# Paired 16-bit one-hots and a first batch finished ahead of the dense slots in an edge-sorting graph kernel

**Profile.** How to read it: one execution, slowest core, us unless ns; L and a number is a source line. 1 busy time by engine, 2 the same in 40 slices (tenths; PEclk the granted TensorE clock), 3 DMA queues, 4 the chain that set the end, 5 groups by cost and what they waited for, 6 DMA issues and landing times.

```text
span 2039.8 us, 30868 instructions
## 1 busy us (share of the span) xinstructions
PE 1583.7 (78%) x9081; PEld 1340.7 (66%) x9081; DVE 1300.2 (64%) x3067; ACT 888.2 (44%) x2606; POOL 1452.2 (71%) x1351
## 2 busy tenths in 40 slices
PE   3678888769888745269888888988897889889871
PEld 2466676668777644157777777777776668777751
DVE  8799999889988872144554554555454445554546
ACT  0566766657766553023333333333333333333323
POOL 4068878887888787677777777777777777777710
PEclk9988988879998867579999999999999999999975
DMA  2111110011111102343434343433434343443303
GB/s 86 57 44 45 45 45 27 6 44 45 45 45 45 44 6 65 60 105 103 106 103 103 103 106 103 103 103 103 103 101 103 100 106 105 103 104 103 101 24 126
DMA packets 206265, 156.60 MB, mean 77 GB/s; under 512 B 143354, under 2 KB 177676, under 8 KB 206092
## 3 DMA queue, kind: packets, MB, share of 16 engines
q0 software_dynamic: 55232, 113.59, 19.7%
q1 hardware_dynamic: 150860, 40.90, 9.1%
HBM read 139.76 MB, written 14.64 MB: 76 GB/s over the span
## 4 chain that ended last, share of the span: by engine, by line
POOL 30%; issue 13%; DMA 9%; DVE 2%; PE 2%; SPq 2%; ACT 1%; DVEq 0%; POOLq 0%; ACTq 0%
POOL arena L658 29%; DMA arena<-xn_rows,arena 9%; PE bank L1491 2%; SPq L546 1%; ACT side L1482 1%; POOL sorted_records L641 1%; DVE arena L1235 0%; DVE arena L1237 0%; DVE arena L1105 0%; DVE arena L1099 0%; SPq L551 0%; SPq L549 0%; DVE base L1277 0%; DVE arena L1242 0%; DVE arena L1234 0%
## 5 line engine op out<-in xcount | busy, mean ns | idle before, releaser
L1491 PE MATMUL bank<-arena 128*128 128x128 f32 (+3 forms) x6320 | 1148.7, 338 | 199.8 <-SPq L542 94.6
L1491 PEld LDWEIGHTS bank<-arena 128*128 128x128 f32 (+1 forms) x6320 | 981.0, 188 | 344.7 <-issue 204.2
L658 POOL DMA_INDIRECT arena<-xn_rows,arena x852 | 852.1, 1000 | 265.9 <-issue 244.3
L641 POOL DMA_INDIRECT sorted_records<-arena x448 | 574.7, 1283 | 203.0 <-issue 138.2
L1099 DVE SCALAR_TENSOR_TENSOR arena<-io,arena 128x320 bf16<-128x320 f32 (+1 forms) x204 | 98.4, 482 | 147.6 <-issue 44.0
L1105 DVE TENSOR_TENSOR arena<-arena 128x640 f32<-128x640 bf16 (+1 forms) x204 | 164.0, 804 | 30.2 <-DVE arena L1099 1.5
L1491 PE MATMUL bank<-arena,base 128*128 128x128 f32 (+3 forms) x766 | 136.8, 320 | 21.7 <-ACT base L1293 11.8
L1153 DVE CUSTOM_DVE_ANT_0 arena<-arena 128x256 f32<-128x256 f32 x98 | 37.8, 422 | 176.4 <-ACT arena L1415 176.4
L1491 PEld LDWEIGHTS bank<-arena,base 128*128 128x128 f32 (+2 forms) x766 | 128.0, 243 | 23.3 <-ACT base L1293 12.2
L1158 DVE SCALAR_TENSOR_TENSOR att_prod<-sg,att_neg 128x9 f32<-128x9 f32 x49 | 8.4, 171 | 202.9 <-ACT sg L1423 202.9
L1453 ACT ACTIVATE arena<-bank 128x256 f32<-128x256 f32 x49 | 18.8, 383 | 260.0 <-PE bank L1491 260.0
(11 more groups left out here) (304 smaller groups left out, 1955.8 us busy)
## 6 DMA issues: line engine op xcount, KB each, us to landing
arena<-xn_rows,arena POOLq DMA_INDIRECT x852
arena<-in_x SPq DMA_DIRECT2D x24, 512.0 KB, 4.0
sorted_records<-arena POOLq DMA_INDIRECT x448
xn_rows<-arena SPq DMA_DIRECT2D x12, 512.0 KB
arena<-xn_rows SPq DMA_DIRECT2D x12, 512.0 KB
out<-base SPq DMA_DIRECT2D x4, 1024.0 KB
arena<-in_L_ffn_w SPq DMA_DIRECT2D x2, 1024.0 KB, 6.3
arena<-sorted_records SPq DMA_DIRECT2D x54, 32.0 KB, 3.4
```

The costliest lines, as they stand in the source:

```text
L641: pool.indirect_dma_start(rec_dram, bass.IndirectOffsetOnAxis(ap=idx[0:PR, par, u:u + 1], axis=0), stage_rec[0:PR, par, u * 8:(u + 1) * 8] ...
L658: pool.indirect_dma_start(gring[:, c % GR, :], None, xn_dram, bass.IndirectOffsetOnAxis(ap=rring[:, c, 3:4].bitcast(I32), axis=0)).then_in ...
L1491: return pe.matmul(out_, lhsT, rhs, start=start, stop=stop, **kw)
```

**Timings so far.**

| what | value |
|---|---|
| time, median of 3 | 2040.97 us (2038.9 to 2041.8) |
| the profiled execution: time, span | 2041.57 us, 2039.8 us |
| busy: PE, DVE, ACT, POOL | 1583.7, 1300.2, 888.2, 1452.2 us |
| POOL scatters L641 / gathers L658, busy | 574.7 us in 448 / 852.1 us in 852 |
| DVE busy in 160 to 240 us / in 700 to 800 us | 77.91 of 80 / 56.18 of 100 us |
| granted PE clock in 80 to 700 / 800 to 860 us | 0.85 to 0.93 / 0.60 |
| first scatter of batch 0 | 112.12 us |
| DVE slot 0 begins (L721) / slot 1 begins (L842) | 56.15 us / 84.38 us |
| DVE idle in slot 0, before L829 | 8.49 us |
| free-word arithmetic L985 to L999 (slot 1, DVE) | 105.00 to 108.66 us |

**Computes.**

```python
xn = layernorm(x)                                  # x: 6250 x 256
low  = relu(segment_sum(w1[:, None] * (xn @ W_low)[dst],  src, 6250))   # 106250 edges
high = relu(segment_sum(w2[:, None] * (xn @ W_high)[dst], src, 6250))
mlp  = relu(xn @ W_mlp)
x = x + attention_mix(low, high, mlp) + linear_attention_block(xn)
x = x + ffn_on_top_half(layernorm(x))
```

**Change tried.** There are two parts. First, `one_hot` and `cells` no longer compare an operand that is broadcast along the innermost dimension. Each number is first copied twice side by side into a small bfloat16 tile, and the comparison runs over pairs, so that the innermost dimension of every operand is two neighbouring 16-bit elements. `cells` also compares with the bfloat16 ramp instead of the int32 one. Second, batch 0 is carried through to its addresses and its staged records before the slots begin, on VectorE, ScalarE and TensorE; the slots then skip its later parts. The subtraction for the bias moves to the front, the matmul that spreads the start table moves into slot 0 between two key and value products, `ranks(1)` moves to the end of slot 0 on TensorE, and `free_words` moves from slot 1 to slot 14.

```diff
+        twice = r1.take([P, BB, 2], BF16)
+        cell_twice = r1.take([P, BB, 2], BF16)
...
             def one_hot(g):
+                dve.tensor_copy(twice[:, :, :], bkt[:, ds(g * BB, BB)].unsqueeze(2).to_broadcast([P, BB, 2])).then_inc(S("twice_set"), 1)
...
+                dve.wait_ge(S("twice_set"), g + 1)
                 for s in range(GROUPS):
-                    ins = dve.tensor_tensor(oh[:, s * GS:(s + 1) * GS, :], bkt[:, ds(g * BB + s * GS, GS)].unsqueeze(2).to_broadcast([P, GS, NB]),
-                                            iota_b[:, 0:NB].unsqueeze(1).to_broadcast([P, GS, NB]), ALU.is_equal)
+                    t = slice(s * GS, (s + 1) * GS)
+                    ins = dve.tensor_tensor(oh[:, t, :].rearrange("p j (h e) -> p j h e", e=2),
+                                            twice[:, t, :].unsqueeze(2).to_broadcast([P, GS, NB // 2, 2]),
+                                            iota_b[:, 0:NB].rearrange("p (h e) -> p h e", e=2).unsqueeze(1).to_broadcast([P, GS, NB // 2, 2]),
+                                            ALU.is_equal)
...
             def cells(g):
-                dve.tensor_tensor(cell[:, :, :], gci[:, :].unsqueeze(2).to_broadcast([P, BB, GC]),
-                                  ramp[:, 0:GC].unsqueeze(1).to_broadcast([P, BB, GC]), ALU.is_equal).then_inc(S("cell_hot"), 1)
+                dve.tensor_copy(cell_twice[:, :, :], gci[:, :].unsqueeze(2).to_broadcast([P, BB, 2])).then_inc(S("cell_twice_set"), 1)
+                dve.wait_ge(S("cell_twice_set"), g + 1)
+                dve.tensor_tensor(cell[:, :, :].rearrange("p j (h e) -> p j h e", e=2),
+                                  cell_twice[:, :, :].unsqueeze(2).to_broadcast([P, BB, GC // 2, 2]),
+                                  iota_b[:, 0:GC].rearrange("p (h e) -> p h e", e=2).unsqueeze(1).to_broadcast([P, BB, GC // 2, 2]),
+                                  ALU.is_equal).then_inc(S("cell_hot"), 1)
...
-                if is_batch(g):
+                if in_slot(g):
                     cells(g)
                     cell_records(g)
-                if first:
-                    wkv_weights()
-                if isinstance(g, int) and g == 1:
-                    free_words()
...
+                if isinstance(g, int) and g == MIX + 1:
+                    dve.wait_ge(S("starts_read"), 1)
+                    free_words()
...
+            cells(0)
+            cell_records(0)
+            dve.wait_ge(S("diff_ready"), 1)
...
+            step_mask(0)
+            ln_moments(0, 0)
+            wkv_weights()
+            ln_apply(0, 0)
+            destinations(0, 0)
...
             copy_rank(0)
+            quotients(0, 0, 0)
+            quotients(0, 1, 0)
             ln_sqrt(0)
+            quotients(0, 2, 0)
+            stage_records(0, 0)
             schedule(act, slot)
...
+                            if isinstance(g, int) and g == 0 and t == 2:
+                                spread_starts()
+                            if isinstance(g, int) and g == 0 and t == 3:
+                                pe.wait_ge(S("starts_read"), 1)
                             kv_product(kv, t)
...
-                if more and not (isinstance(g, int) and g == 0):
+                if more:
                     ranks(g + 1)
 
+            permute(0, 0, 0)
+            chunk_dests(0)
+            permute(0, 1, 0)
+            permute(0, 2, 0)
             schedule(pe, slot)
```

More of the change, by code:

```diff
@@ L379, in is_batch, with in_slot @@
             return not isinstance(g, int) or 0 <= g < G
+        def in_slot(g):
+            return is_batch(g) and not (isinstance(g, int) and g == 0)
         def parity(a, par):
@@ L917, in slot @@
                     ln_moments(ln, 1 - par)
-                if is_batch(g - 1):
+                if in_slot(g - 1):
                     destinations(g - 1, 1 - par)
@@ L1015, in wkv_weights @@
                 dve.sem_inc(S("wkv_ready"), 1)
+            dve.wait_ge(S("qkv_loaded"), 32)
+            bv = bqkv[:, :].rearrange("p (h s c) -> p h s c", h=HEADS, s=3)[:, :, 1:3, :]
+            bm = bmean[:, :].rearrange("p (h s) -> p h s", s=2)
+            step(dve.tensor_reduce(bm, bv, AX.X, ALU.add))
+            step(dve.tensor_scalar(bm, bm, 1.0 / HC, None, ALU.mult))
+            step(dve.tensor_tensor(bkv[:, :].rearrange("p (h s c) -> p h s c", h=HEADS, s=2), bv,
+                                   bm.unsqueeze(3).to_broadcast([P, HEADS, 2, HC]), ALU.subtract))
+            dve.sem_inc(S("bkv_ready"), 1)
             M = H1 * HG
@@ L1050, in _ @@
             find_ties(0)
-            ln_moments(0, 0)
             pick_rank(0)
             place(0, 0)
[L1054 to L1062, removed]
             dve.wait_ge(S("gstart_ready"), 1)
@@ L1066, in _ @@
                                      ALU.add, ALU.subtract).then_inc(S("delta_ready"), 1)
+            cells(0)
+            cell_records(0)
+            dve.wait_ge(S("diff_ready"), 1)
+            step(dve.tensor_copy(ddi[0:NR, :], bank[7][0:NR, 0:G]))
+            step(dve.tensor_scalar(dlo[0:NR, :], ddi[0:NR, :], 255, None, ALU.bitwise_and))
+            step(dve.tensor_tensor(dig[0:NR, :, 0], ddi[0:NR, :], dlo[0:NR, :], ALU.subtract), False)
+            step(dve.tensor_copy(dig[0:NR, :, 1], dlo[0:NR, :]))
+            dve.wait_ge(S("const"), 18)
+            step_mask(0)
[3 more added lines that the diff above has]
+            destinations(0, 0)
             step(dve.tensor_copy(pclip[:, :], bank[6][0:1, 128:128 + NR]))
@@ L1080, in _ @@
             dve.tensor_copy(packed[:, :], words[:, :]).then_inc(S("ptab_ready"), 1)
-            dve.wait_ge(S("diff_ready"), 1)
             dve.wait_ge(S("starts_spread"), 1)
[L1083 to L1089, removed]
+            dve.tensor_copy(far[:, :, :], bank[7][:, P:P + 2 * NB].rearrange("p (s b) -> p s b", s=2)).then_inc(S("starts_read"), 1)
             schedule(dve, slot)
@@ L1368, in slot @@
                     copy_xt(quad, pr, n, done, ready)
-                if is_batch(g - 1):
+                if in_slot(g - 1):
                     stage_records(g - 1, 1 - par)
-                if mix is None and is_batch(g):
+                if mix is None and in_slot(g):
                     quotients(g, 0, par)
@@ L1496, in ranks @@
                 pe.wait_ge(S("many_set"), 4 * g + 4)
-                wait(pe, S("idx_ready"), g - 1)
+                wait(pe, S("idx_ready"), 1 if isinstance(g, int) and g == 1 else g - 1)
                 R = bank[0][:, 0:RANKS]
@@ L1530, in _ @@
             mm(bank[7][0:NR, 0:G], halfdiff[0:NR, 0:NR], delta[0:NR, :], True, True).then_inc(S("diff_ready"), 1)
-            pe.wait_ge(S("ptab_ready"), 1)
-            mm(bank[7][:, P:P + 2 * NB], ones_f[0:1, :], starts[0:1, :, :].rearrange("o s b -> o (s b)"), True, True).then_inc(S("starts_spread"), 1)
             def chunk_dests(g):
                 pe.wait_ge(S("steps_set"), g + 1)
-                pe.wait_ge(S("rank_copied"), G if isinstance(g, int) and g == G - 1 else g + 2)
+                pe.wait_ge(S("rank_copied"), min(g + 2, G) if g else 1)
                 sv = steps[:, :].rearrange("p (u q) -> p u q", u=UNITS)
@@ L1646, in kv_tail, with spread_starts @@
                 mm(bank[5][:, 0:KVW], zero_b[:, 0:P], zero_b[:, :], False, True, skip_group_check=True).then_inc(S("kv_summed"), 1)
+            def spread_starts():
+                pe.wait_ge(S("ptab_ready"), 1)
+                mm(bank[7][:, P:P + 2 * NB], ones_f[0:1, :], starts[0:1, :, :].rearrange("o s b -> o (s b)"), True, True).then_inc(S("starts_spread"), 1)
             def slot(g, par, kv, ln, post, mix, mixed):
@@ L1668, in slot @@
                 turn(0)
-                if is_batch(g - 1):
+                if in_slot(g - 1):
                     permute(g - 1, 2, 1 - par)
                 turn(1)
-                if is_batch(g - 1):
+                if in_slot(g - 1):
                     chunk_dests(g - 1)
                 if isinstance(g, int) and g == 0:
-                    ranks(1)
                     pe.wait_ge(S("wkv_ready"), 1)
```

**After the run.** New time over old: 0.9761, so faster.

| | before | changed |
|---|---|---|
| median | 2039.17 us (8 runs, 2033.58 to 2041.8) | 1989.79 us (8 runs, 1986.88 to 1991.63) |
| profiled execution: time, span | 2041.57, 2039.8 us | 1986.16, 1984.4 us |
| DVE busy, POOL busy | 1300.2, 1452.2 us | 1253.3, 1403.7 us |
| scatters, busy | 574.7 us | 526.9 us |
| granted PE clock, mean | 0.916 | 0.926 |

The ratio is 0.9761, 95% interval 0.9748 to 0.9775: 49 us less, with 46 to 51 in the interval.

The account below looks back on a forecast made before the run. The prediction took the run of 448 scatters on POOL as the bound, at one pace with VectorE in the first half. Savings of 34 + 12 = 46 us, gathers unchanged, gave 1995 us, range 1978 to 2018.

Parts of the forecast that it names:

- term for the pairs: Paired one-hots and cells in VectorE's slots: POOL gains 1.3 us a batch over 26 batches, 34 us.
- The rate of the pairs: VectorE's slot: one-hots 3.35 to 1.9 us, cells 1.15 to 0.65, less 0.45 for two copies: 1.5 us a slot.
- The saving per batch: POOL's scatters: longest loses 1.45 us, faster cells may hold POOL more; 1.3 us a batch over 26 batches, 34 us.
- What a held scatter costs: POOL scatter meeting the one-hots takes 3.90 us, waiting for them and the sum behind; it should lose 1.45 us.
- The early first batch: Slot 1 begins some 5 us sooner, loses 3.9 us of free-word arithmetic; batch 1 scatters at about 125 us: 12 us.
- Batch 0 itself saves nothing: Batch 0's 25 us on POOL waited only for its own inputs, so its earlier start saves nothing further.
- The other side: Pairs keep the old rate, copies cost 0.45 us a slot, first-slot waits eat the early start: 2049 us; slower 0.05.

**Why the prediction was right, and where its steps were off.**

The forecast was 1995 us with 1978 to 2018; measured were 1989.8, that is 49 us less and not 46. The main cause of the gain is that VectorE's comparisons are shorter: the paired one-hots and cells without the early batch take 45 us off, the early batch without them 7. The first phase ends with the last of 448 scatters on POOL (GpSimd), 55 us sooner in the traces, and the gather phase behind it kept its length (1209.9 and 1209.5 us). That the sum came so near is in part luck: its term for the pairs was too small, and the place where scatters meet the one-hots, which it did not consider, stayed where it was.

**The rate of the pairs.** The step read the rate of another 16-bit operation with a stride of one, 0.57 ns an element, and expected 1.9 us for the three one-hots and 0.65 for the cells. They take 1.82 and 0.66. VectorE's slot fell by 1.66 us, 26.06 to 24.40, where 1.5 were forecast. The Trainium skill, page "VectorE: DVE Perf Modes", section "What auto-detection actually checks", says that an operation takes the mode 2×_1P where every tensor is 16-bit with a step of one, and section "Mode 2×_1P — pack two bf16 into one 32-bit read" that this mode gives two results a cycle. The trace agrees: one comparison of 980 elements took 1.17 us with an operand repeated element by element, and takes 0.61 with pairs as the innermost dimension.

**The saving per batch.** The step took 1.3 us a batch over 26 batches, 34 us, as time that POOL is held less while it scatters. The trace gives 38.6 us from the first scatter of batch 1 to the end. The size was near, the mechanism right for the later half. From batch 1 to 12 it is 17.3 us, and there VectorE's slot decides: POOL's period, 26.1 us and then 24.4, is VectorE's slot; POOL was held 22.9 us less (64.3 to 41.4), and gave 5.5 of it back waiting for addresses. From batch 12 on it is 21.3, and there POOL's held time decides: 75.4 to 54.6 us, the one-hots' share 31.3 to 7.9. With the old comparison put back in batches 16 to 27 alone, 17.5 us of the whole were lost. The step also read POOL as never idle for longer than its gap of 0.30 us; behind the first scatter of batch 1 that holds but for three waits, of 2.29, 3.53 and 1.74 us. And it feared that faster cells might hold POOL more, and took less than the 1.45 for it; the scatter beside them was held 0.50 us before and 0.26 after.

**What a held scatter costs.** The step took the scatter of the first slots, 3.90 us, as typical, and said that it would lose the same 1.45 us as the one-hots. The first is wrong for the later slots, where such a scatter mostly takes 3.08 us; the loss is right in both: 3.90 to 2.47 us up to batch 11, 3.08 to 1.61 in most batches behind. The timeline of the kernel before, VectorE and POOL, a later slot:

```profile
466.76 3.35 DVE L723 TENSOR_TENSOR arena<-arena,iota_b 128x980 bf16<-128x980 bf16 x3
...
467.87 3.08 POOL L641 DMA_INDIRECT sorted_records<-arena  x1 [0.30 <-issue]
```

The loss is the length that the one-hots lose because the meeting hardly moved: the scatter begins 1.1 us behind their start before and 1.04 after, and is held for what is left of them. Nothing in the forecast said that it would stay. A single useless reduction of 1.1 us ahead of the one-hots moved the meeting to their start (held 1.74 us in place of 0.65) and cost 12 us, two of them cost 7. So some 10 us of the measured gain hang on where the scatters happen to meet the one-hots. The step also had the scatter wait for the sum behind the one-hots. It did not: the one of 3.90 us ends at 128.22 us, 0.84 behind the one-hots, while the sum (L734 to L740) runs from 127.42 to 129.54.

**The early first batch.** The step gave 12 us for an earlier start of batch 1, 3 of them from two slots that the pairs shorten; in the trace it is 16.4. Slot 1 begins at 76.5 us, 7.9 sooner where 5 were forecast, the free-word arithmetic takes another 3.8 us out of slot 1 (it moved to slot 15, not 14), two slots shorter by 1.66 give 3.3, and 1.0 comes from a misreading: 137.3 us is the last scatter of batch 0, and batch 1 began at 139.08, 1.8 us behind its addresses, where it now begins 0.8 us behind them. In the kernel with the early batch and the old comparisons the 11.2 us at batch 1 had shrunk to 8.4 at the last scatter and 7 in the time. Split by part, the forecast was 9 us for the early batch, which brings 7 alone, and 37 for the pairs, which bring 45 alone.

**Batch 0 itself saves nothing.** The step said that POOL's 25 us on batch 0 were never behind anything but their own inputs, so that their earlier start would save nothing. That held. POOL ends batch 0 at 85.2 us and then stands still for 37.4 us, and for 40.9 in the kernel with the early batch and the old comparisons, which gains 7 us and not 30.

**The other side.** The rival was that pairs keep the old rate and only the copies are paid for, 2049 us. The pairs run at 0.61 us a one-hot, so it did not come. It also feared first-slot waits between TensorE and VectorE. In slot 0 VectorE does wait 5.98 us for TensorE's matmul of the start table, but slot 1 comes sooner all the same.

**What to carry to other kernels.**

Where GpSimd issues indirect DMAs beside VectorE, count VectorE operations with two tensor inputs in SBUF twice: once for VectorE's own slot, and once for how long they hold the scatter that meets them; see for each stretch which of the two ends last. The held time depends on where the two runs meet, so a small shift of work can cost some 10 us over a dozen slots through the meeting alone, and a comparison of two kernels should read the held scatters before it credits an edit. Work that is done early for an engine which then waits for its next input gains only what it takes out of the slots.

**What the runs showed of the hardware that was not expected.**

A scatter on POOL that takes 0.96 us undisturbed is caught when it begins 0.04 us ahead of three two-input 16-bit comparisons, or up to 1.1 us behind their start. It then ends about 0.84 us behind the last of them (it took 2.70, 2.52, 1.61 us beside paired ones, 3.14 us beside old ones). One that begins 0.23 us ahead takes 0.97, one at 0.16 ahead 0.96. A reduction beside a scatter leaves it at 0.96. The Trainium skill, page "SBUF — State Buffer", section "Who interferes with whom", says that a VectorE instruction with two inputs in SBUF contends with a GpSimd instruction that reads SBUF, that a reduction never does, and infers that a two-input operation does not stall the making of DMA descriptors. By the first two, the trace agrees (2.70 us beside the comparisons, 0.96 beside a reduction). On the last it differs, and the measurement decides: the indirect DMAs are held by 1.7 us beside three paired comparisons (2.70 us in all) and by 2.9 beside three old ones (3.90 us).

Two tensor inputs are not the only case. One operation with a single 16-bit input and output, over 2,048 elements, holds a scatter as well; the timeline of the changed kernel, VectorE and POOL:

```profile
122.53 0.75 DVE L815 TENSOR_SCALAR arena<-arena 99x2048 bf16<-99x2048 uint16 x1
...
122.68 1.43 POOL L647 DMA_INDIRECT sorted_records<-arena  x1 [37.44 <-DVE arena L825]
```

The scatter ends 0.83 us behind that operation, and is held 0.47 us. From batch 12 on this one operation holds the scatters 5.6 us in all, out of 54.6.

Three comparisons back to back let no scatter in before the third was through, yet where two comparisons of the old form were put ahead of the one-hots, the scatter that met them (1.96 us) was held for the first only: it ended at 582.55 us, about 0.85 behind the point at which the first ends and the second begins. What makes that difference stays open.
